# Down projection of the experts: 512-column matmuls over the high and low weights side by side, halves of the bank joined by VectorE

**Profile.** One profiled execution on the slowest core, in us unless ns is written; L12 is line 12 of the kernel. 1 busy time (PEld: TensorE's weight loads), 2 busy tenths in 40 slices (PEclk: granted clock), 3 DMA queues, 4 the chain that ended last, 5 costly groups with the idle time before them and its releaser, 6 DMA issues.

```text
span 2857.2 us, 52625 instructions
## 1 busy us (share of the span) xinstructions
PE 2597.7 (91%) x16512; PEld 1362.0 (48%) x16512; DVE 2243.2 (79%) x3753; ACT 1880.4 (66%) x3495; POOL 569.8 (20%) x796
## 2 busy tenths in 40 slices
PE   7789999999999999999999999978379999999993
PEld 3323223223223223223322222227279999999993
DVE  8898778778878878778778787707568998888885
ACT  0027777767777767777777677763168888888882
POOL 0332202202202202202203100015722222222222
PEclk9879999999999999999999999996589999999997
DMA  1000000000000000000001000003545464554434
GB/s 65 15 1 1 1 1 1 1 2 1 1 1 1 1 2 1 1 1 1 1 19 42 1 1 1 1 5 107 178 140 144 114 171 117 139 149 115 115 55 136
DMA packets 85336, 132.25 MB, mean 46 GB/s; under 512 B 15648, under 2 KB 74400, under 8 KB 79008
## 3 DMA queue, kind: packets, MB, share of 16 engines
q1 hardware_dynamic: 63264, 101.21, 11.2%
q0 software_dynamic: 21888, 28.72, 5.4%
HBM read 164.52 MB, written 40.87 MB: 72 GB/s over the span
## 4 chain that ended last, share of the span: by engine, by line
PE 80%; DVE 8%; issue 4%; ACT 3%; POOL 3%; DMA 1%; ACTq 0%; SPq 0%; POOLq 0%; DVEq 0%
PE bank L584 19%; PE bank L596 18%; PE wide L554 14%; PE bank L716 12%; PE wide L735 6%; PE bank L735 6%; POOL slots L477 3%; PE bank L541 2%; ACT probs L787 2%; DVE mpart L931 1%; PE bank L562 1%; PE wide L701 1%; DVE qk L909 1%; DVE kq L906 1%; DVE kq L903 1%
## 5 line engine op out<-in xcount | busy, mean ns | idle before, releaser
L787 ACT ACTIVATE probs<-bank 128x512 f32<-128x512 f32 x2048 | 1166.2, 596 | 452.2 <-PE bank L584 420.4
L931 DVE TENSOR_REDUCE mpart<-wide 128x1 f32<-128x1024 f32 x1024 | 1222.7, 1219 | 302.3 <-PE wide L554 299.1
L584 PE MATMUL bank<-kq 98*128 98x512 bf16 x2048 | 780.7, 386 | 45.6 <-ACT probs L787 16.6
L554 PE MATMUL wide<-kq 96*128 96x512 bf16 x2048 | 625.8, 388 | 18.8 <-DVE mpart L931 10.0
L584 PEld LDWEIGHTS bank<-kq 98*128 98x128 bf16 x2048 | 195.1, 96 | 887.2 <-ACT probs L787 740.1
L596 PE MATMUL bank<-probs,vw 128*20 128x512 f32 x4096 | 541.1, 600 | 8.1 <-ACT probs L787 5.8
L716 PE MATMUL bank<-w_r,h_r 128*128 128x256 f32 x2880 | 384.3, 283 | 1.2 <-DVE kq L1141 1.2
L716 PEld LDWEIGHTS bank<-w_r,h_r 128*128 128x128 f32 x2880 | 362.6, 192 | 1.4 <-DVE kq L1141 1.4
L488 POOL DMA_INDIRECT acc<-kq,dest x120 | 194.0, 1617 | 547.3 <-DVE kq L1141 506.7
L554 PEld LDWEIGHTS wide<-kq 96*128 96x128 bf16 x2048 | 193.0, 99 | 130.3 <-DVE mpart L931 24.2
L735 PE MATMUL wide<-x_r,w_r 128*128 128x256 f32 x1440 | 209.2, 289 | 6.4 <-DVE w_r L1093 4.9
(11 more groups left out here) (148 smaller groups left out, 2257.4 us busy)
## 6 DMA issues: line engine op xcount, KB each, us to landing
v_all<-w_exp SPq DMA_DIRECT2D x120, 1024.0 KB
kq<-slots SPq DMA_DIRECT2D x60, 264.0 KB, 3.1
bdn_sb<-b_exp SPq DMA_DIRECT2D x60, 128.0 KB, 2.1
kq<-x_t SPq DMA_DIRECT2D x8, 512.0 KB, 3.6
v_all<-x SPq DMA_DIRECT2D x4, 1024.0 KB, 9.8
acc<-kq SPq DMA_DIRECT2D x4, 1024.0 KB, 4.7
v_all<-acc SPq DMA_DIRECT2D x4, 1024.0 KB, 9.9
out<-v_all SPq DMA_DIRECT2D x4, 1024.0 KB, 4.5
```

The lines of the kernel that those rows point to most:

```text
L554: last = nc.tensor.matmul(wide[i % 2][:, c * 512:(c + 1) * 512], kq[0:SPLIT, slot, 0, h, t * P:(t + 1) * P], kq[0:SPLIT, slot, 1, h, half ...
L584: nc.tensor.matmul(banks[4 + h % 2][:, :], kq[0:ROWS, slot, 1, h, kt * P:(kt + 1) * P], kq[0:ROWS, slot, 0, h, qc * QC:(qc + 1) * QC], sta ...
L787: nc.scalar.activation(probs[:, step % 2, h, :], banks[4 + h % 2][:, :], ACT.Exp, scale=float(1.0 / np.sqrt(HD))).then_inc(s_exp, 1)
L931: nc.vector.tensor_reduce(mpart[:, h, i // NK, i % NK:i % NK + 1], wide[i % 2][:, :], X, ALU.max).then_inc(s_Sred, 1)
```

**Starting point.**

| what | value |
|---|---|
| median of 3 runs | 2859.5 us (2859.08 to 2860.89) |
| span of the profiled execution | 2857.2 us |
| TensorE matmul busy, whole span | 2597.7 us (91%) |
| VectorE busy, whole span | 2243.2 us (79%) |
| ScalarE busy, whole span | 1880.4 us (66%) |
| down matmuls (L716), 128x256, 2880 of them | 384.3 us busy, mean of one 283 ns |
| attention's score matmuls (L554), bf16, 512 columns, 2048 of them | mean of one 388 ns |
| from 2400 to 2600 us: TensorE, VectorE, ScalarE busy | 200.00, 179.38, 163.67 us |
| granted TensorE clock from 2400 to 2600 us | 1.00 |
| last down matmuls (45 of them) on the chain of waits | 2807.00 us, for 5.67 us |

**Reference program.**

```python
gate_logits = jnp.einsum('bsd,de->bse', x, Wg)
topw, sel = jax.lax.top_k(gate_logits, K)              # K = 3 of E = 12
topw = jax.nn.softmax(topw.astype(jnp.float32), axis=-1)
cw = jnp.einsum('bsk,bske->bse', topw, jax.nn.one_hot(sel, E, dtype=x.dtype))
h = jax.nn.gelu(jnp.einsum('bsd,edh->ebsh', x, Wup) + bup[:, None, None, :], approximate=False)   # H = 1024
y = jnp.einsum('ebsh,ehd->ebsd', h, Wdown) + bdown[:, None, None, :]                              # D = 256
return jnp.einsum('bse,ebsd->bsd', cw, y)
```

**Patch.** The matmul with the high part of h now takes both planes of the down weights as its 512 moving columns and writes the whole bank: the left half gathers high times high, the right half high times low. The matmul with the low part of h and the high weights is added to the right half. VectorE joins the halves: it first writes bias times gate weight to `y_sb`, then adds each half of the bank times the gate weight with a fused multiply and add, for both blocks of rows.

```diff
@@ down
+                part = slice(WUP + hc * D, WUP + (hc + 1) * D)
                 for t in range(STT):
-                    for a, b in PAIRS:
-                        last = nc.tensor.matmul(banks[6 + t][:, 0:D], h_r[:, slot, a, hc, t * P:(t + 1) * P],
-                                                w_r[:, slot, b, WUP + hc * D:WUP + (hc + 1) * D],
-                                                start=(hc == 0 and a + b == 0), stop=(hc == HC - 1 and a == 1))
+                    nc.tensor.matmul(banks[6 + t][:, :].rearrange("p (k d) -> p k d", k=2), h_r[:, slot, 0, hc, t * P:(t + 1) * P],
+                                     w_r[:, slot, :, part], start=(hc == 0), stop=(hc == HC - 1))
+                    last = nc.tensor.matmul(banks[6 + t][:, D:2 * D], h_r[:, slot, 1, hc, t * P:(t + 1) * P],
+                                            w_r[:, slot, 0, part], start=False, stop=(hc == HC - 1), skip_group_check=True)
                     if hc == HC - 1:
                         last.then_inc(s_down, 1)
@@ result
                 for t in range(STT):
-                    dve.wait_ge(s_down, STT * i + t + 1)
-                    nc.vector.tensor_tensor(y_sb[:, slot, t], banks[6 + t][:, 0:D], bdn_sb[:, slot], ALU.add).then_inc(s_ystep, 1)
-                for t in range(STT):
-                    dve.wait_ge(s_ystep, STT * i + t + 1)
-                    nc.vector.tensor_scalar(y_sb[:, slot, t], y_sb[:, slot, t], wsel[:, slot, t:t + 1], None, ALU.mult).then_inc(s_y, 1)
+                    nc.vector.tensor_scalar(y_sb[:, slot, t], bdn_sb[:, slot], wsel[:, slot, t:t + 1], None, ALU.mult).then_inc(s_ystep, 1)
+                for k in range(2):
+                    for t in range(STT):
+                        if k == 0:
+                            dve.wait_ge(s_down, STT * i + t + 1)
+                        dve.wait_ge(s_ystep, 2 * STT * i + STT * k + t + 1)
+                        nc.vector.scalar_tensor_tensor(out=y_sb[:, slot, t], in0=banks[6 + t][:, k * D:(k + 1) * D],
+                                                       scalar=wsel[:, slot, t:t + 1], in1=y_sb[:, slot, t],
+                                                       op0=ALU.mult, op1=ALU.add).then_inc(s_y if k else s_ystep, 1)
```

**Predicted.** TensorE was taken to bound the experts' stage at 11.96 us per tile; saving 16 x 13 ns = 0.21 us per tile, 12.5 us over 60 tiles, with VectorE's extra work absorbed, gave 2847 us, range 2833 to 2864.

**After the run.** The edit hardly moved the run time (+0.2%).

The changed kernel takes 2867.12 us (median of 20 runs, 2864.32 to 2869.49), the kernel before 2860.84 us in the same runs; the ratio is 1.002, with a 95% interval of 1.0014 to 1.0027. It is slower by about 6 us. The profiled execution has a span of 2865.8 us, where the one before had 2857.2 us.

The account below looks back on a forecast made before the run.

Parts of the forecast that it names:

- That TensorE sets the time of the experts' stage: Experts' stage: TensorE's groups follow one another without a gap, 11.96 us per tile over 60 tiles.
- The saving per wide matmul: Down matmuls on TensorE: about 13 ns saved in each of a tile's 16 triples, 12.5 us over 60 tiles.
- The fixed part beside the columns: TensorE's down matmuls: each 256-column matmul pays about 13 ns beside its columns, 0.107 us of 0.12.
- The case that was named beside it: Down matmuls: the fixed part belongs to columns, not matmuls; nothing won, time near 2860 us.
- That VectorE's work would grow by 0.66 us per tile: VectorE's result: four fused operations replace two additions, about 0.33 us each reading the bank, 0.26 us from SBUF.
- the two waits of 1.03 us: VectorE's waits for ScalarE, 0.52 and 0.51 us per tile, absorb its added work and leave 0.37 us.
- the end would take a few tenths of a us longer: End of the kernel: the last result takes a few tenths of a us longer.
- the sum that stopped at VectorE's waits: VectorE per tile: 0.66 us added against 1.03 us of waits; 0.37 us left exceeds TensorE's 0.21 us shrinkage.
- The strongest way to the other side: VectorE becomes the limit with 0.5 us per fused operation: period 12.27 us, about 2878 us; slower overall had chance 0.16.

**Why the prediction was wrong.**

The prediction was 2847 us, faster, with a range of 2833 to 2864; measured were 2867.12 us against 2860.84, slower by a ratio of 1.002.

**The main cause.** With the halves joined by VectorE, y, the expert's result that VectorE hands to GpSimd, is ready about 1 us later in a tile. SyncE waits for y before it loads a bias, and the load of the next expert's up weights stands behind that in its order; so it is issued 7.8 instead of 6.8 us into the tile. It then runs beside GpSimd's accumulating transfers, which are later too, and takes 8.0 us, with 180 to 270 GB/s in all, instead of at most 5.6 us at up to 410. At each of the 11 changes of expert ScalarE waits for it (16.3 us in all) and TensorE behind ScalarE. With only the bias loads moved behind the weight loads in SyncE's order, the changed kernel took 2855.34 us: the waits had cost 11.8 us. The same move on the kernel before gave 2860.57 against 2860.38 us, so the move takes back nothing but that loss.

**Step by step.**

- That TensorE sets the time of the experts' stage was right for all tiles but those at a change of expert, and it is right everywhere once the weights are on time.
- The saving per wide matmul was right in kind and twice too large. The fixed part beside the columns was taken as 13 ns per matmul, 0.21 us per tile and 12.5 us in all, from the difference between a bf16 matmul's pitch and that of the fp32r ones. The 512-column fp32r matmul took 0.235 us against 2 x 0.12: 5 to 7 ns are saved per wide matmul, 0.1 us per tile. The case that was named beside it, that the fixed part belongs to columns, is nearer the truth. With the wide matmuls alone the kernel took 2854.67 us against 2860.29, a gain of 5.6 us.
- That VectorE's work would grow by 0.66 us per tile was too little: four fused operations 0.39 us apart, not 0.33, make 0.91 us. That the two waits of 1.03 us absorb it was right for VectorE's own time: with the weights on time it still waits 14.9 us in 55 tiles. That the end would take a few tenths of a us longer was right too: behind the last down matmul 44.6 us, 44.2 before.
- The step that failed is the sum that stopped at VectorE's waits: VectorE's added work was taken to be absorbed there, and the later y was put at nothing. It asked whether VectorE's work fits into the tile, and not who waits for y. The strongest way to the other side was looked for in a VectorE that is too slow, with 0.5 us per fused operation and a time of 2878 us; measured were 0.39 us, and the loss came on the queue of SyncE, though VectorE had time left. VectorE's new operations alone, with the old matmuls, took 2868.98 us against 2860.29, a loss of 8.7 us, with 12.8 us of waits for weights.

**Why the load met the other transfers.** Without the accumulating transfers, and with SyncE just as late, ScalarE waited 0.6 us instead of 16.3 and the kernel took 2851.03 us. With them, but with the load issued 1.4 us earlier in the tile, a load that still took 8.4 us cost 0.46 us. So neither half by itself gives the loss that was measured. A load of 8.0 us with the old issue, 6.8 us into the tile, would by estimate still make ScalarE wait about 0.5 us (6.8 + 8.0 against the 14.3 us at which ScalarE wants it), a third of the wait. The Trainium skill, page "DMA: Bandwidth & Descriptors", section "Queues, rings and completion order", says that each DMA engine takes turns, packet by packet, between the queues that have work. The trace agrees in part: from 2417 to 2418 us, with both under way, packets of both move, and all together 269 GB/s where the load alone had up to 410. But from 2415 to 2416 us no packet of the accumulating transfer moved and the load still had only 180 GB/s, with a busy share of the DMA engines of 0.48. Taking turns is not all of it, and what else held the load up stays open.

**What is read and not shown.** Of 120 accumulating transfers GpSimd needed about 3.06 us for handing over 34 and about 4.5 us for 10, in the stretch shown 3.06 us where it needed 1.54 us before; the mean went from 1617 to 2277 ns. The long ones lie where VectorE works almost without a pause on operations with two inputs in SBUF, as from 2408.74 on. The Trainium skill, page "SBUF — State Buffer", section "SBUF: two separate sides", says that VectorE, with two SBUF inputs, and a GpSimd operation that reads SBUF hold a shared pair of ports exclusively, one after the other. The trace would fit that, with the 0.52 us pause that it had before at 2402.71 to 2403.23 gone; no run isolated it. The long ones come with VectorE's new operations: with VectorE's result as before and the wide matmuls the mean was 1646 ns, with VectorE's new operations and the old matmuls 2259 ns. By themselves they cost next to nothing: with the bias load moved the mean was still 2248 ns, and the kernel took 2855.34 us. How much of the accumulating transfers' delay comes from this and how much from the later y stays open.

**What doesn't belong to the change.** In the profiles of the kernel before and of the changed one, the experts' first slots are cast at 2084.25 us before and at 2088.41 us after. These 4.2 us arise in stages that are the same in both kernels, so the spans of two profiles differ by more than the medians, and the medians are what the sum is held against: 5.6 us won by the wide matmuls, 11.8 lost by the waits, which makes +6.2; measured +6.3. The two halves run alone don't add up so well: 5.6 us won and 8.7 lost make +3.1. ScalarE's waits for weights were 12.8 us with the old matmuls and 16.3 with the wide ones, which goes the right way; no run tried whether it is all of the difference.

**What to carry to other kernels.**

Ask of every result that a change makes later: who waits for it, and what stands behind that wait in the same queue. An engine with time left can still cost time, if another engine's in-order queue waits for one of its results and has the next prefetch behind it. A prefetch that was never waited for has a margin to be read before the change: when it was issued, when it was through, when it was used, and which other transfers lie close by. Put loads whose condition comes late behind the ones that are wanted first.

**What was not expected of the hardware.**

At a granted clock of 1.00 an fp32r matmul cost 0.12 us with 256 moving columns and 0.235 us with 512, while a bf16 one with 512 columns cost 0.21 us: most of what an fp32r matmul pays beyond its columns in bf16 grew with the columns, and widening saved 5 to 7 ns per wide matmul. A fused multiply and add with one input in PSUM (128x256, float32) had a mean of 474 ns and followed the last one after 0.39 us; an addition of the same size with one input in PSUM had 418 ns and 0.33 us. A load of 1 MB, the second one at each change of expert, took 4.9 to 5.5 us from issue to last packet before, and 7.6 to 8.0 us after. In that time 144 to 147 packets of accumulating transfers began before (one transfer of 128 KB), and 265 to 273 after (nearly two).
